# bf16 parts of queries and keys by subtraction on TensorE, weights on 128 partitions, three quads of heads whole

## The chip, the cores and the metric

One Trainium2 chip, the same program on 8 of its cores, each with its own data. The metric is device time in microseconds (us) of the slowest core; lower is better. Each core has TensorE (PE, its weight load is PEld), VectorE (DVE), ScalarE (ACT), GpSimd (POOL) and SyncE (SP). Each takes its instructions in a fixed order, and semaphores tie them together.

## The reference

One transformer layer over 2,048 tokens of width 128, in float32: causal attention with 16 heads of 8, then a gated feed-forward of inner width 352 whose inputs and weights are rounded to FP4 in blocks of 16.

```python
x = x + attention(layernorm(x), Wq, Wkv, Wo)     # sim -> causal mask -> exp(sim - max) @ v / sum -> @ Wo.T
x = x + ffn(layernorm(x))

def fp4_quant_dequant(x):                        # blocks of 16 along the last dimension
    scale = jnp.maximum(jnp.max(jnp.abs(xb), -1, keepdims=True) / 6.0, 1e-12)
    return _GRID[jnp.searchsorted(_MID, jnp.abs(xb / scale))] * jnp.sign(xb) * scale

def ffn(x):
    h = silu(fp4_linear(x, w_gate)) * fp4_linear(x, w_up)
    return fp4_linear(h, w_down)                 # both operands through fp4_quant_dequant
```

## The kernel before

**Data.** Core c owns the 256 tokens c, c+8, c+16, ..., in two segments of 128. It computes keys and values of all 2,048 tokens itself, in four chunks of 512, and the queries of its own.

**Setup.** The blocks "q", 0, 1, 2, 3 pass through `ln_stats`, `ln_rstd` (GpSimd), `ln_norm`, `x_T` (transposes on TensorE), `proj` and, for the chunks, `proj_v`. The scores need float32 precision from bf16 products, so each block of projected values is split into three bf16 parts: part 1 is the value rounded, part 2 the rounded rest, part 3 the rest of that. ScalarE rounds parts 1 and 2 (L942, L946, L952). The step `rest_1` subtracts part 1 and `part_3` subtracts part 2. VectorE does both for "q" and chunks 0 to 2, GpSimd for chunk 3. The query block is also scaled and split into two half-zero copies by VectorE (L1058). A DMA per product row then spreads a part into the tile `QP` (six for the queries) or `KP` (six for each chunk): 30 transfers of 128 KB, 18 issued by GpSimd (`POOL_SPREADS`), 12 by SyncE. One product over 96 rows (six part pairs of two heads' eight dimensions) gives a score at nearly full precision. Further rows carry the maximum.

**Attention.** Heads form four quads. A run (lo, hi, g) covers the row groups lo to hi (32 own tokens each; 0 to 4 are segment 0, 4 to 8 segment 1) of quad g. The list `RUNS` names seven runs. A unit is the part of a run within one segment, nine in all. For each bank of 512 scores (`score`: TensorE, plus a causal mask product where it is diagonal) VectorE reduces maxima (L1023). When a unit is through, `max` negates them, GpSimd splits them into bf16, and `max_T` (TensorE, ScalarE) writes them into rows of `QP`. Only when all units of a run have that do its `prob` steps start: TensorE computes the transposed scores less the maximum, ScalarE takes the exponential (L932) into one of 12 slots, GpSimd masks diagonal ones (L851), and `pv` multiplies by the values in fp32 into the eighth PSUM bank, which `acc` copies out when the run ends (L938). `out_T` transposes and divides. A segment's output projection waits for all four quads of it.

**Feed-forward.** The weights load with 88 partitions a tile. Quantising a tensor takes nine steps in a row (`quantise`, L772 to L790). There are four jobs of 256 columns for gate and up, two of 176 for down, and per segment two for the input and two for the hidden layer. VectorE does all of them but those that `POOL_JOBS` gives to GpSimd: steps 6 to 8 of the gate and up weights, step 8 of the input and steps 6 to 8 of the hidden layer for segment 0. Segment 1 is ranked urgent, segment 0 comes in between.

**Order.** A planner (`make_orders`) lays out each engine's order ahead of time from a cost for each step, a rank for each kind and a patience for each engine. It also hands out the seven PSUM banks: at most three to scores and two to exponentials at a time. Its orders are fixed in the program, so an engine that comes to a step whose input is late stands still, whatever is behind it. `warm` steps are idle products that keep TensorE busy. The weights' quantisation may start when the last unit's maxima are done (`WEIGHTS_BEHIND`).

Of the kernel before, what the change touches and what calls it, by code (L numbers as in the profile page):

```python
# [25 lines left out]
P = 128  # L26
# [41 lines left out]
W_ROWS = 88  # L68
W_TILES = 2 * INNER // W_ROWS
W_JOBS = W_TILES // 2  # L70
Q_STEPS = 9
WARM_UP = 40
# [4 lines left out]
RUNS = [(0, 2, 0), (0, 4, 3), (0, 4, 1), (0, 8, 2), (2, 8, 0), (4, 8, 1), (4, 8, 3)]  # L77
# [80 lines left out]
def units_of(run):  # L158
# [9 lines left out]
FETCHED, ASKED_AT, FETCH_US = 256, 130, 2.5  # L168
# [8 lines left out]
POOL_DMA_US = 0.8  # L177
# [8 lines left out]
JOBS = [("w", r) for r in range(W_JOBS)] + [("wd", r) for r in range(2)]  # L186
# [6 lines left out]
    "proj_v": (("pe", 1.05), ("act", 0.6)), "part_1": (("act", 0.62),), "part_2": (("act", 0.62),),  # L193
# [12 lines left out]
NO_BANK = {"pv", "warm", "down"}  # L206

IN_ORDER = {"f_stats", "f_rstd", "f_norm", "load", "counts", "ln_stats", "ln_rstd", "ln_norm", "proj", "rest_1", "part_2", "part_3", "max"}

BANK_SHARE = {"score": 3, "prob": 2}  # L210
# [8 lines left out]
def whole_in_bank(b):  # L219

    return b in SPLIT_ON_VEC[1:]


def stages(step):

    kind, *a = step
    if kind == "score":
        u, j = a
        bank = score_banks(u)[j]
        return ("pe", 0.215 + 0.107 * sum(diag for *_, diag, _ in bank)), ("vec", 0.62)  # L230
    if kind == "pv":
        return ("pe", QUAD * max(prob_width(*a) / 2400, 4 * ISSUE_EACH)),
    if kind == "prob":
        run, kt, _ = a
        heads, n = heads_at_once(run, kt), prob_width(run, kt)
        on_pe = ("pe", heads * max(n / 2400, 4 * ISSUE_EACH))
        return (on_pe, ("act", 0.08 + heads * n / 1200)) + ((("pool", 0.25),) if on_diagonal(run, kt) else ())
    if kind == "quant":
        job, i = a
        by = quant_engine(job, i)  # L240
        return (by, QUANT_US[job[0]][i] * (1 if by == "vec" else 1.9)),
# [8 lines left out]
    if kind == "proj":  # L250
        if a[0] == "q":
            return ("pe", 0.6), ("vec", 0.68)
        return ("pe", 1.05), ("act", 0.6 if whole_in_bank(a[0]) else 1.1)
    if kind in ("rest_1", "part_3"):
        return ("vec" if a[0] in SPLIT_ON_VEC else "pool", 0.66 if a[0] in SPLIT_ON_VEC else 1.18),
# [3 lines left out]
def drained_by(step):  # L259

    if step[0] == "proj" and whole_in_bank(step[1]):
        return ("rest_1", step[1]), "vec"
    if step[0] in ("score", "out_T", "out_proj", "gate_up", "down") or step == ("proj", "q"):
        return step, "vec"
    return step, "act"


def needs(step, eng):
# [19 lines left out]
    if kind == "proj" and a[0] == "q" and eng == "pe":  # L288
        return after("x_T", "q") + after("load_w", extra=LOAD_LATENCY)
    if kind == "counts" and a[0] == 0:  # L290
        return after("load_w", extra=LOAD_LATENCY)
    if kind == "spread" and eng != "dma":
        b, r = a
        part = (Q_PARTS if b == "q" else K_PARTS)[r]
        first = ("part_1" if b == "q" else "proj", b)
        part_there = [(first, "act", 0.0)] if part == 0 else after(("part_2", "part_3")[part - 1], b)
# [37 lines left out]
    if kind == "warm":  # L334
        return {"start": [], "x": after("out_proj", SEGS - 1), "h": after("gate_up", SEGS - 1, 0)}[a[0]]
    chain = {"ln_rstd": "ln_stats", "ln_norm": "ln_rstd", "x_T": "ln_norm", "proj": "x_T", "proj_v": "x_T", "part_1": "proj",
             "part_2": "rest_1", "part_3": "part_2", "out_T": "acc", "out_proj": "attn_T", "f_stats": "out_proj",
             "f_rstd": "f_stats", "f_norm": "f_rstd", "max_T": "max"}
    if kind == "rest_1":
        return [(("part_1" if a[0] == "q" else "proj", a[0]), "act", 0.0)]  # L340
# [12 lines left out]
def all_steps():  # L353
    steps = [(kind, b) for kind in ("load", "ln_stats", "ln_rstd", "ln_norm", "x_T", "proj", "rest_1", "part_2", "part_3")
# [3 lines left out]
    steps += [("qp_zero",), ("ones",), ("load_w",), ("load_wf",), ("part_1", "q"), ("w_T", 0), ("w_T", 1), ("wd_T",)]  # L358
# [25 lines left out]
def rank(step):  # L384
# [23 lines left out]
    if kind in ("load_w", "qp_zero", "ones"):  # L408
# [129 lines left out]
def bass_preln_attention_fp4_ffn(nc, x_keys, x_own, w_attn, w_gate_up, w_down, out):  # L538
# [12 lines left out]
    tanh_no, silu_no = numbers("act", "gate_up"), numbers("vec", "gate_up")  # L551

# [5 lines left out]
    for eng in ("act", "vec"):  # L558
        drains = [users_by_drain[s, eng] for s in orders[eng] if (s, eng) in users_by_drain]
        drain_no.update({s: (eng, i + 1) for i, s in enumerate(drains)})  # L560

    with ExitStack() as ctx:
# [15 lines left out]
        wgu_in = sb("wgu_in", [W_ROWS, W_TILES, D], F32)  # L578
# [6 lines left out]
        head_scale = sb("head_scale", [P, 2], F32)  # L585
# [9 lines left out]
        qk_rest = sb("qk_rest", [P, blocks_n, CHUNK], F32)  # L595
# [732 lines left out]
```

## Time and profile before

| | |
|---|---|
| median of 3 runs | 115.22 us (115.08 to 115.5) |
| profiled execution, its own time | 114.28 us |
| its span on the slowest core | 112.5 us (cores: 110.7 to 112.5) |
| granted TensorE clock, mean | 0.970 on that core, 0.985 on the others |
| last maximum of the scores | at 69.44 us |
| last accumulator copied | at 92.77 us |

The span runs from a core's first to its last instruction; the execution's time includes what lies around it (1.78 us here). A clock of 1.00 is 2.4 GHz, of 0.50 is 1.2 GHz. Busy times of neighbouring instructions overlap a little at their ends, so a start-to-start distance is what one of a row costs. L12 is line 12 of the kernel.

### The profile page before, as it was taken

How to read it: one execution, taken by the hardware profiler on the slowest of the kernel's cores; microseconds unless marked ns; L12 is line 12 of the kernel's file. 1: busy time of each engine (PE TensorE's matmuls, PEld its weight loads, DVE VectorE, ACT ScalarE, POOL GpSimd, SP SyncE). 2: the span in 40 equal slices, each digit the busy share in tenths (PEclk: the TensorE clock that was granted, in tenths of full speed). 3: DMA queues.
4: the chain of work that ended last, by engine and by line, in shares of the span. 5: the costliest groups of instructions: out<-in, count | busy, mean ns of one | idle time of the engine just before them, and what ended most of it. 6: DMA issues, size and time to landing. Idle time of an engine off the chain costs nothing.

```text
span 112.5 us, 5387 instructions; the slowest of 8 cores (110.7 to 112.5 us)
## 1 busy us (share of the span) xinstructions
PE 97.8 (87%) x2262; PEld 78.0 (69%) x2262; DVE 95.1 (85%) x297; ACT 67.3 (60%) x154; POOL 61.4 (55%) x182
## 2 busy tenths in 40 slices
PE   2959899989996998999999899979809996939996
PEld 2948677648764686668767568858709785929995
DVE  4829999779999999999999999999991471998941
ACT  3970538655607892799877968999924653102220
POOL 7465999769955564435720434899940560206400
PEclk9999999999999999999999999999985599999999
DMA  2996076887530000000000000000000000000010
GB/s 54 177 301 179 7 229 200 259 249 210 163 99 0 6 9 0 6 6 0 6 6 0 6 0 6 9 9 0 6 3 0 6 6 0 6 0 0 0 29 23
DMA packets 4011, 6.39 MB, mean 57 GB/s; under 512 B 635, under 2 KB 2683, under 8 KB 3987
## 3 DMA queue, kind: packets, MB, share of 16 engines
q1 hardware_dynamic: 2835, 3.16, 9.8%
q0 software_dynamic: 864, 2.36, 7.0%
q10 hardware_dynamic: 288, 0.52, 2.5%
q8 instruction: 18, 0.29, 1.0%
q14 instruction: 6, 0.05, 0.2%
HBM read 1.98 MB, written 0.13 MB: 19 GB/s over the span
## 4 chain that ended last, share of the span: by engine, by line
DVE 60%; PE 19%; DMA 9%; POOL 8%; issue 3%; SPq 0%; ACT 0%; POOLq 0%
DVE part_max L1023 39%; DMA x_sb<-x_keys 6%; PE ps L1128 6%; POOL rstd L860 3%; PE ps L1206 3%; DVE q_a L779 3%; DMA KP<-parts 3%; DVE q_m L784 2%; DVE q_scale L772 2%; POOL QP L882 2%; PE ps L1259 2%; PE ps L1274 2%; DVE q_m L782 2%; PE ps L1179 2%; POOL KP L882 1%
## 5 line engine op out<-in xcount | busy, mean ns | idle before, releaser
L1023 DVE TENSOR_REDUCE part_max<-ps 128x1 f32<-128x512 f32 (+1 forms) x73 | 44.0, 673 | 0.6 <-PE ps L1163 0.6
L932 ACT ACTIVATE probs<-ps 128x512 f32<-128x512 f32 (+9 forms) x100 | 39.5, 468 | 6.1 <-PE ps L1206 2.9
L1179 PE MATMUL ps<-QP,KP 128*32 128x256 bf16 (+14 forms) x672 | 30.5, 259 | 0.1
L1158 PE MATMUL ps<-KP,QP 128*32 128x512 bf16 (+1 forms) x320 | 27.1, 359 | 0.6 <-DMA KP<-parts 0.5
L851 POOL TENSOR_SCALAR_AFFINE_SELECT probs<-probs 128x64 f32<-128x64 f32 (+1 forms) x76 | 18.4, 255 | 12.5 <-ACT probs L932 11.0
L1206 PE MATMUL ps<-probs,V 128*9 128x128 f32 (+14 forms) x672 | 25.1, 258 | 0.0
L1128 PE MATMUL ps<-ident_b 128*128 128x128 bf16 x310 | 21.4, 227 | 2.0 <-POOL ident_b L838 2.0
L1179 PEld LDWEIGHTS ps<-QP,KP 128*32 128x32 bf16 x672 | 18.2, 98 | 5.7 <-DVE part_max L1023 1.0
L1128 PEld LDWEIGHTS ps<-ident_b 128*128 128x128 bf16 x310 | 19.8, 103 | 2.9 <-POOL ident_b L838 2.0
L1206 PEld LDWEIGHTS ps<-probs,V 128*9 128x9 f32 x672 | 15.7, 93 | 3.1
L1158 PEld LDWEIGHTS ps<-KP,QP 128*32 128x32 bf16 x320 | 9.8, 95 | 3.5 <-issue 0.8
L1163 PE MATMUL ps<-strip_mask,ident_b 128*32 128x256 bf16 x128 | 8.6, 272 | 0.0
L882 POOL DMA_DIRECT2D KP<-parts x14 | 7.5, 538 | 1.0 <-ACT parts L946 1.0
L786 POOL TENSOR_TENSOR q_a<-q_a,q_m 88x256 f32<-88x256 f32 (+1 forms) x6 | 4.1, 691 | 5.1 <-DVE q_m L784 5.1
L895 POOL CAST neg_parts<-neg_max 128x4 bf16<-128x4 f32 (+1 forms) x9 | 2.1, 229 | 8.4 <-DVE neg_max L1030 8.4
L982 ACT CAST QP<-ps 3x512 bf16<-3x512 f32 (+1 forms) x9 | 4.8, 530 | 2.7 <-PE ps L1234 2.6
L905 POOL TENSOR_SCALAR f_var_eps<-f_mean_var 128x1 f32<-128x1 f32 x2 | 0.5, 227 | 9.5 <-DVE f_mean_var L1090 9.5
L1225 PE MATMUL ps<-xn_T,wa 128*128 128x512 f32 (+1 forms) x10 | 5.1, 594 | 0.2
L860 POOL TENSOR_TENSOR rstd<-var_eps,minus_half 128x4 f32<-128x4 f32 (+1 forms) x5 | 5.0, 1003 | 0.4
L1219 PE MATMUL ps<-ident,xn 128*128 128x128 f32 x18 | 3.6, 295 | 1.8 <-DVE xn L1051 1.8
L946 ACT CAST parts<-qk_rest 128x512 bf16<-128x512 f32 x5 | 3.1, 618 | 3.3 <-DVE qk_rest L719 1.4
L1219 PEld LDWEIGHTS ps<-ident,xn 128*128 128x128 f32 x18 | 2.3, 140 | 3.7 <-DVE xn L1051 2.3
(105 smaller groups left out, 148.9 us busy)
## 6 DMA issues: line engine op xcount, KB each, us to landing
KP<-parts POOLq DMA_DIRECT2D x14, 128.0 KB, 2.9
KP<-parts SPq DMA_DIRECT2D x10, 128.0 KB, 3.1
x_sb<-x_keys SPq DMA_DIRECT2D x3, 256.0 KB, 7.1
QP<-parts POOLq DMA_DIRECT2D x4, 128.0 KB, 2.6
wgu_in<-w_gate_up SPq DMA_DIRECT2D x1, 352.0 KB
wa<-w_attn ACTq DMA_DIRECT2D x1, 256.5 KB, 3.2
x_sb<-x_keys ACTq DMA_DIRECT2D x1, 256.0 KB, 7.3
QP<-parts SPq DMA_DIRECT2D x2, 128.0 KB, 2.9
```

The costliest lines, as they stand in the source:

```text
L851: nc.gpsimd.affine_select(out=newest, in_=newest, compare_op=ALU.is_ge, fill=0.0, base=CORES - 1, pattern=[[0, heads], [CORES, SUB]], chan ...
L860: nc.gpsimd.tensor_tensor(rstd[:, k, 0:t], var_eps[:, k, 0:t], minus_half[:, 0:t], ALU.pow).then_inc(rstd_done, 1)
L882: pool.dma_start(dst[r:MAX_ROW:PRODUCTS], parts[:, block_no(b), which[r]]).then_inc(qk_spread_2[b], 16)
L932: nc.scalar.activation(probs[:, i % P_RING, 0:n], ps[:, bank_of[step], 0:n], ACT.Exp).then_inc(prob_done, 1)
L1023: ins = nc.vector.tensor_reduce(maxima[:, slots[0]:slots[-1] + 1:slots[-1] - slots[0] or 1], pieces, AX_X, ALU.max)
L1128: pe.matmul(ps[:, ACC_BANK, OWN:OWN + P], ident_b[:], ident_b[:], start=True, stop=True, skip_group_check=True)
L1158: mm = pe.matmul(ps[GROUP * h:GROUP * (h + 1), slot, col:col + w], QP[:, 2 * g + k, head, GROUP * r:GROUP * (r + 1)], KP[:, 2 * g + k, k0: ...
L1163: mm = pe.matmul(ps[GROUP * h:GROUP * (h + 1), slot, col - STRIP:col], ident_b[:, 0:GROUP], strip_mask[:], start=False, stop=True, skip_gr ...
L1179: mm = pe.matmul(tile[c:c + GROUP, k * w:(k + 1) * w], KP[:, pair, kt * P + c:kt * P + c + GROUP], QP[:, pair, :, subs.start * SUB:subs.st ...
L1206: mm = pe.matmul(ps[rows:rows + DH + 1, ACC_BANK, end - n:end], V1[:, kt, g * QUAD + h, :], probs[:, i % P_RING, h % heads * n:(h % heads ...
L1219: mm = pe.transpose(bank[:, t * P:(t + 1) * P], xn[:, block_no(a[0]), t], ident[:])
L1225: mm = pe.matmul(bank[:, 0:w], wq if a[0] == "q" else wk, xn_T[:, n, 0:w], start=True, stop=True)
```

## The change

1. **Splitting.** The projection stays in its PSUM bank. VectorE or ScalarE rounds it into part 1. TensorE multiplies part 1 by minus the identity into the same bank, which leaves the rest; that is rounded into part 2, subtracted in the same way, and rounded into part 3. GpSimd and `rest_1` drop out; of the 15 roundings VectorE has the eight in `CASTS_ON_VEC`, ScalarE seven.
2. **Query scaling** moves ahead of the projection: VectorE scales the query weights into two half-zero copies, and two products fill the bank.
3. **Weights** load over 128 partitions: two jobs of 352 columns for gate and up, one of 352 for down. The transposes follow (five whole tiles and two halves of 64 rows).
4. **Runs.** Six, three of them whole quads; the last one is the whole quad 1. Nine units as before.
5. **Placement.** 13 spreads on GpSimd, 17 on SyncE. The input and hidden-layer quantisations are all on VectorE. The weights' quantisation may start one unit earlier. Up to six banks for scores. The planner has other costs, ranks and patiences, and plans the weights' transposes 1.5 us later than it expects their inputs (`W_SLACK`).

```diff
-W_ROWS = 88
-W_TILES = 2 * INNER // W_ROWS
-W_JOBS = W_TILES // 2
+W_TILES = 2 * INNER // P
+W_LEFT = 2 * INNER - W_TILES * P
+W_JOBS = 2
 Q_STEPS = 9
+W_SLACK = 1.5
 WARM_UP = 40
 WARM_STEP = 3
 DOWN_ROWS = HALF // 2
 DOWN_TILES = INNER // DOWN_ROWS
 
-RUNS = [(0, 2, 0), (0, 4, 3), (0, 4, 1), (0, 8, 2), (2, 8, 0), (4, 8, 1), (4, 8, 3)]
+RUNS = [(0, 2, 3), (2, 4, 3), (0, 8, 0), (0, 8, 2), (4, 8, 3), (0, 8, 1)]
 UNITS = [(max(lo, s * GROUPS), min(hi, (s + 1) * GROUPS), g) for lo, hi, g in RUNS for s in range(SEGS)
          if lo < (s + 1) * GROUPS and hi > s * GROUPS]
 SETUPS = ("q", *range(CHUNKS))
-SPLIT_ON_VEC = ("q", 0, 1, 2)
-WEIGHTS_BEHIND = len(UNITS) - 1
-POOL_JOBS = {"w": (6, 7, 8), "wd": (), "x": (8,), "h": (6, 7, 8)}
+CASTS_ON_VEC = (("q", 2), (0, 0), (0, 2), (1, 0), (1, 1), (1, 2), (2, 0), (2, 1))
+WEIGHTS_BEHIND = len(UNITS) - 2
+POOL_JOBS = {"w": (6, 7, 8), "wd": (), "x": (), "h": ()}
 
 ACT_LOADS = (1,)
-POOL_SPREADS = (("q", 0), ("q", 1), ("q", 4), ("q", 5), (0, 0), (0, 3), (0, 4), (0, 5), (1, 0), (1, 3), (1, 5), (2, 1),
-        (2, 2), (2, 3), (2, 5), (3, 0), (3, 1), (3, 2))
+POOL_SPREADS = (("q", 2), ("q", 4), ("q", 5), (0, 3), (0, 4), (0, 5), (1, 2), (1, 3), (1, 4), (2, 1), (2, 2), (2, 3), (2, 4))
...
-BANK_SHARE = {"score": 3, "prob": 2}
+BANK_SHARE = {"score": 6, "prob": 2}
...
 def drained_by(step):
 
-    if step[0] == "proj" and whole_in_bank(step[1]):
-        return ("rest_1", step[1]), "vec"
-    if step[0] in ("score", "out_T", "out_proj", "gate_up", "down") or step == ("proj", "q"):
+    if step[0] == "proj":
+        return ("part_3", step[1]), cast_engine(step[1], 2)
+    if step[0] in ("score", "out_T", "out_proj", "gate_up", "down"):
         return step, "vec"
...
+        slack = W_SLACK if kind in ("w_T", "wd_T") else 0.0
+        return [need for job in jobs for need in after("quant", job, Q_STEPS - 1, extra=slack)]
...
-PATIENCE = {"pe": 0.21, "act": 0.24, "vec": 0, "pool": 0, "sp": 0.48, "dma": 0.27}
-
-RANK = {"score": -1.89, "max": -15.35, "ffn": 119.59, "weights": 32.7, "setup": (-24.19, -23.66, -9.68, -14.61, -1.34),
-        "proj_v": 98.07, "pv_lag": -26.41}
+PATIENCE = {"pe": 0.2403, "act": 0.4337, "vec": 0.0976, "pool": 0.1523, "sp": 0.1002, "dma": 0.2563}
+
+RANK = {"score": 39.8257, "max": -47.0346, "ffn": 95.5641, "weights": 62.1175, "setup": (-26.2676, -28.0551, -3.5352,
+        -14.8919, 2.1982), "proj_v": 125.9998, "pv_lag": -46.3038}
...
+        def wait_cast(eng, b, part):
+
+            step = ("proj", "part_2", "part_3")[part], b
+            by, n = cast_no[step]
+            eng.wait_ge(cast_done[step[0]][by], n)
+
+        def cast(eng, copy, step):
+
+            kind, b = step
+            part = ("proj", "part_2", "part_3").index(kind)
+            if kind == "proj":
+                eng.wait_ge(shared_filled, filled(step))
+            else:
+                eng.wait_ge(rest_filled, rest_no[step] + 1)
+            copy(parts[:, block_no(b), part], ps[:, bank_of["proj", b]]).then_inc(cast_done[kind][cast_engine(b, part)], 1)
...
+                elif kind == "q_scaled":
+
+                    vec.wait_ge(wq_cleared, 1)
+                    vec.wait_ge(w_loaded, 16)
+                    for head in range(2):
+                        cols = slice(head * P // 2, (head + 1) * P // 2)
+                        nc.vector.tensor_scalar(wq_heads[:, head, cols], wq[:, cols], DH ** -0.5, None,
+                                                ALU.mult).then_inc(wq_scaled, 1)
...
+                elif kind in ("part_2", "part_3"):
+
+                    b, part = a[0], ("part_2", "part_3").index(kind)
+                    wait_cast(pe, b, part)
+                    pe.wait_ge(idents_ready, 2)
+                    pe.matmul(ps[:, bank_of["proj", b]], minus_ident_b[:], parts[:, block_no(b), part], start=False, stop=True,
+                              skip_group_check=True).then_inc(rest_filled, 1)
...
+                            pe.wait_ge(wq_scaled, 2)
+                            for head in range(2):
+                                mm = pe.matmul(bank[:, head * OWN:(head + 1) * OWN], wq_heads[:, head], xn_T[:, n, 0:OWN],
+                                               start=(head == 0), stop=True, skip_group_check=True)
+                        else:
                             pe.wait_ge(w_loaded, 16)
-                        mm = pe.matmul(bank[:, 0:w], wq if a[0] == "q" else wk, xn_T[:, n, 0:w], start=True, stop=True)
...
-                        for r in range(half):
-                            mm = pe.transpose(bank[:, r * W_ROWS:(r + 1) * W_ROWS], wgu_in[:, a[0] * half + r],
-                                              ident[0:W_ROWS, 0:W_ROWS])
+                        for r in range(TILES * a[0], min(W_TILES, TILES * (a[0] + 1))):
+                            mm = pe.transpose(bank[:, r % TILES * P:(r % TILES + 1) * P], wgu_in[:, r * P:(r + 1) * P], ident[:])
+                        if a[0] == 1:
+
+                            k0, c0 = W_TILES * P, W_TILES % TILES * P
+                            for half in range(2):
+                                rows = slice(half * W_LEFT, (half + 1) * W_LEFT)
+                                mm = pe.matmul(ps[rows, b, c0:c0 + W_LEFT], wgu_in[rows, k0:k0 + W_LEFT], ident[rows, rows],
+                                               start=True, stop=True, skip_group_check=True)
```

## Rows read from the trace of the kernel before

**Rows 1.** The page: busy time of each engine, share, instructions.
```profile
PE 97.8 (87%) x2262; PEld 78.0 (69%) x2262; DVE 95.1 (85%) x297; ACT 67.3 (60%) x154; POOL 61.4 (55%) x182
```

**Rows 2.** Busy time by stretch (PE, PEld, DVE, ACT, POOL), granted clock, DMA share.
```profile
10.00:15.00 5.00, 4.34 (x51) 3.34 (x49) 4.93 (x24) 1.72 (x3) 4.58 (x8) 1.00 0.26 68
20.00:25.00 5.00, 4.51 (x48) 2.97 (x49) 3.64 (x8) 3.08 (x6) 3.55 (x8) 1.00 0.84 251
50.00:60.00 10.00, 9.99 (x290) 7.44 (x284) 9.97 (x18) 8.65 (x23) 4.53 (x22) 1.00 0.01 3
69.50:81.00 11.50, 10.77 (x422) 9.01 (x414) 11.29 (x47) 11.30 (x29) 10.99 (x27) 1.00 0.02 6
81.00:84.40 3.40, 0.00 (x0) 0.00 (x0) 3.29 (x8) 1.15 (x4) 1.75 (x3) 0.83 0.01 2
84.40:90.10 5.70, 5.63 (x75) 4.82 (x79) 2.06 (x11) 3.46 (x8) 1.52 (x5) 0.50 0.01 3
92.80:112.50 19.70, 15.67 (x202) 14.70 (x202) 12.86 (x65) 3.78 (x12) 3.79 (x8) 1.00 0.03 8
```

**Rows 3.** The chain that ended last: start, duration, what.
```profile
19.63 3.04 DMA KP<-parts
...
42.69 0.17 DVE neg_max L1030
...
69.44 0.17 DVE neg_max L1030
...
92.77 0.28 ACT acc_sb L938
```

**Rows 4.** Groups of instructions: count, busy us, mean ns, idle before them.
```profile
L1023 DVE TENSOR_REDUCE part_max<-ps 128x1 f32<-128x512 f32 (+1 forms) x73 | 44.0, 673 | 0.6 <-PE ps L1163 0.6
L932 ACT ACTIVATE probs<-ps 128x512 f32<-128x512 f32 (+9 forms) x100 | 39.5, 468 | 6.1 <-PE ps L1206 2.9 <-PE ps L1179 2.1
...
L851 POOL TENSOR_SCALAR_AFFINE_SELECT probs<-probs 128x64 f32<-128x64 f32 (+1 forms) x76 | 18.4, 255 | 12.5 <-ACT probs L932 11.0
...
L719 DVE TENSOR_TENSOR qk_rest<-ps,parts 128x512 f32<-128x512 f32 x3 | 2.0, 674 | 0.0
```

**Rows 5.** Busy time by stretch of L932, the exponentials, alone.
```profile
69.50:81.00 11.50, 10.64 (x26) 1.00 0.02 6
81.00:93.00 12.00, 4.24 (x11) 0.72 0.01 3
```

**Rows 6.** In order of time, first chunk of keys: start, duration, count.
```profile
15.38 0.58 ACT L952 CAST parts<-ps 128x512 bf16<-128x512 f32 x1 [1.22 <-PE ps L1225]
...
18.54 0.69 DVE L728 TENSOR_TENSOR parts<-qk_rest,parts 128x512 bf16<-128x512 f32 x1
```

**Rows 7.** TensorE in order of time, with idle time before.
```profile
23.45 0.40 PE L1158 MATMUL ps<-KP,QP 128*32 128x512 bf16 x4
23.67 0.30 PE L1163 MATMUL ps<-strip_mask,ident_b 128*32 128x256 bf16 x4
...
75.44 0.39 PE L1206 MATMUL ps<-probs,V 128*9 128x128 f32 x8
75.66 0.31 PE L1179 MATMUL ps<-QP,KP 128*32 128x160 bf16 x8
...
84.47 1.05 PE L1286 MATMUL ps<-ident,wd_in 128*88 128x128 f32 x4 [3.48 <-DVE wd_in L790]
```

**Rows 8.** ScalarE in order of time, first exponentials of a long run.
```profile
45.74 1.55 ACT L932 ACTIVATE probs<-ps 128x512 f32<-128x512 f32 x3 [0.68 <-PE ps L1179]
```

**Rows 9.** VectorE in order of time, the end of the kernel.
```profile
95.59 0.29 DVE L1084 TENSOR_TENSOR x<-ps,x_q 128x128 f32<-128x128 f32 x1 [1.47 <-PE ps L1246]
...
98.18 0.35 DVE L772 TENSOR_REDUCE q_scale<-fx 128x4 f32<-128x64 f32 x2
...
100.13 0.35 DVE L790 TENSOR_TENSOR fx<-q_a,q_scale 128x64 f32<-128x64 f32 x2
...
107.84 0.33 DVE L790 TENSOR_TENSOR hg<-q_a,q_scale 128x176 f32<-128x176 f32 x1
```

More of the change, by code:

```diff
@@ L105, in spread_queue, with cast_engine @@
     return "pool" if (b, r) in POOL_SPREADS else "sync"
+def cast_engine(b, part):
+    return "vec" if (b, part) in CASTS_ON_VEC else "act"
 def score_banks(u):
@@ L183 @@
             "h": (0.29, 0.15, 0.16, 0.30, 0.21, 0.21, 0.29, 0.29, 0.29),
[2 rows of a table removed]
[L186 removed]
+            "w": (0.47, 0.16, 0.2, 0.48, 0.31, 0.31, 0.47, 0.47, 0.47)}
+JOBS = [("w", r) for r in range(W_JOBS)] + [("wd",)]
 JOBS += [(name, m, half) for name in "xh" for m in range(SEGS) for half in range(2)]
@@ L229, in stages @@
         bank = score_banks(u)[j]
-        return ("pe", 0.215 + 0.107 * sum(diag for *_, diag, _ in bank)), ("vec", 0.62)
+        return ("pe", 0.215 + 0.107 * sum(diag for *_, diag, _ in bank)), ("vec", 0.6)
     if kind == "pv":
@@ L353, in all_steps @@
 def all_steps():
-    steps = [(kind, b) for kind in ("load", "ln_stats", "ln_rstd", "ln_norm", "x_T", "proj", "rest_1", "part_2", "part_3")
+    steps = [(kind, b) for kind in ("load", "ln_stats", "ln_rstd", "ln_norm", "x_T", "proj", "part_2", "part_3")
              for b in SETUPS]
@@ L551, in bass_preln_attention_fp4_ffn @@
     tanh_no, silu_no = numbers("act", "gate_up"), numbers("vec", "gate_up")
+    rest_no = numbers("pe", "part_2", "part_3")
+    cast_no = {}
+    for kind in ("proj", "part_2", "part_3"):
+        for eng in ("act", "vec"):
+            cast_no.update({s: (eng, i + 1) for s, i in numbers(eng, kind).items()})
     step_done, drain_no = {}, {}
@@ L667, in wait_drained @@
                 eng.wait_ge(prob_done, prob_no[step] + 1)
+            elif step[0] == "proj":
+                wait_cast(eng, step[1], 2)
             else:
@@ L697, in quant_views @@
             else:
-                data, rows = hg[:, job[1], job[2] * HALF:(job[2] + 1) * HALF], P
+                data = hg[:, job[1], job[2] * HALF:(job[2] + 1) * HALF]
             n, k = data.shape[-1], JOBS.index(job)
-            small = [q_scale[0:rows, k, j, 0:n // BLOCK] for j in range(3)]
-            return data, q_a[0:rows, k, 0:n], q_m[0:rows, k, 0:n], small, rows, n // BLOCK
-        def split_by(b):
-            return "vec" if b in SPLIT_ON_VEC else "pool"
-        def split_count(b):
-            return sum(split_by(k) == split_by(b) for k in SETUPS[:block_no(b) + 1])
@@ L731, in wait_rest @@
-        def wait_rest(eng, b):
-            if whole_in_bank(b):
-                wait_drained(eng, ("proj", b))
-            else:
-                same = [k for k in SETUPS if split_by(k) == split_by(b) and not whole_in_bank(k)]
-                eng.wait_ge(rest_done[split_by(b)], same.index(b) + 1)
+            small = [q_scale[:, k, j, 0:n // BLOCK] for j in range(3)]
+            return data, q_a[:, k, 0:n], q_m[:, k, 0:n], small, n // BLOCK
         def wait_part(eng, b, part):
@@ L883, in _ @@
                                    parts[:, block_no(b), which[r]]).then_inc(qk_spread_2[b], 16)
-                elif kind in ("rest_1", "part_3"):
-                    split(pool, nc.gpsimd, step)
                 elif kind == "quant":
@@ L990, in _ @@
                     elif kind == "w_T":
-                        last = nc.scalar.copy(wgu_T[:, a[0] * INNER:(a[0] + 1) * INNER], src[:, 0:INNER])
+                        cols = slice(0, CHUNK) if a[0] == 0 else slice(CHUNK, 2 * INNER)
+                        last = nc.scalar.copy(wgu_T[:, cols], src[:, 0:cols.stop - cols.start])
                     else:
@@ L1306, in by_partition, with gate_up_by_partition @@
         return np.ascontiguousarray(np.swapaxes(tiles, -3, -2))
+    def gate_up_by_partition(w):
+        whole = by_partition(w[:W_TILES * P].reshape(W_TILES, P, D)).reshape(P, W_TILES * D)
+        left = np.concatenate([w[W_TILES * P:, :W_LEFT], w[W_TILES * P:, W_LEFT:]])
+        return np.ascontiguousarray(np.concatenate([whole, left], axis=1))
     x = np.asarray(L0_attn_x).reshape(N, D)
```

142 lines of the change are left out of this document (46 added, 96 removed), and 2 rows, old and new, of the table QUANT_US.

## The prediction, made before the result was known

> **What bounds the kernel now.** I began with the page's busy times. VectorE and TensorE both stand near nine tenths, ScalarE at 60% [rows 1], so the shares decide nothing and I went on by stretch. In the setup (10 to 15 us) VectorE is busy 4.93 of 5 us, and between 50 and 60 us it is busy 9.97 of 10, with TensorE beside it at 9.99 [rows 2]. The chain says the same: from the landing of the first chunk's keys (issued at 19.63, 3.04 us long) to the last maximum at 69.44 it is nearly all maximum reductions on VectorE, and it passes a copy of sums by ScalarE at 92.77 [rows 3]. The groups give the size: 73 reductions hold VectorE 44.0 us, about 0.60 each net of the overlap of their ends, with 0.6 us idle before all of them together [rows 4].
>
> Then the bound changes hands. After 69.5 us VectorE works for 14.7 us almost alone on the feed-forward weights, and TensorE, in its fixed order, stands at the first weight transpose: 3.48 us idle before 84.47 [rows 7]. In that stretch it does nothing, and in the one behind it (84.4 to 90.1) its granted clock is 0.50, the 1.2 GHz level, against 1.00 before the stop [rows 2]. ScalarE still owed 4.24 us of exponentials at 81 us [rows 5]. From the last accumulator's copy (92.77) to the end of the span (112.5) are 19.7 us: residual, normalisation, quantisation, gate, up and down. Four parts therefore price the change: the start of the scores, how fast exponentials are eaten meanwhile, the stop, and this tail.
>
> **Setup.** Removed from VectorE: four subtractions from the projection, four for the third part, one scaling: nine of 512 columns at 0.674 [rows 4], 6.1 us. Added: eight casts out of PSUM, a form which VectorE does not run in this trace. The nearest rows are the reduction of as many PSUM columns (0.60) and the subtraction out of PSUM (0.674); I take 0.64, together 5.1 (4.8 to 5.4). Two scalings of 64 columns and a small memset in place of another cost 0.4. Net 0.6 us less (0.3 to 0.9). The Trainium skill (VectorE: DVE Perf Modes, section Why PSUM operands drop a tier) says that an fp32 operand in PSUM keeps VectorE in its slowest mode. That speaks against hoping that a one-input cast beats the subtraction, which ran in 0.674 here; by its table (120 cycles and 512 at 0.96 GHz) eight casts would be an estimated 5.3 us and the net 0.4.
>
> The path through one chunk gets shorter too. Now the first cast starts at 15.38 and the third part ends at 19.23 [rows 6], 3.85 us. Three casts of 0.6 and two TensorE products of about 0.3 (512 columns come every 0.22 [rows 7], plus the drain) are 2.5 us. That would give 1.3 us. Its start could also come earlier, since the query block no longer waits for VectorE, and GpSimd issues 13 spreads and not 18 and splits nothing. I put the first reduction 1.3 us earlier, near 22.2. VectorE, full through the setup, can't pass all of it on: of its 1.36 us idle from 20 to 25 us [rows 2] I count half. The last maximum then comes at 69.5 - 0.6 - 0.6 = 68.3 (67.6 to 69.4). The ten new products and their 2.4 us on TensorE lie mostly in setup slots that now hold fillers.
>
> **The middle: who feeds ScalarE.** Both lists of runs hold 73 reductions, 100 exponentials and 34,816 columns; only their order differs. The exponentials take 39.5 us [rows 4], 0.58 per 512 columns. TensorE spends 0.22 us on a bank of scores, 0.11 on its mask, 0.22 on four fp32 value products [rows 7], and by columns 0.22 on the products ahead of an exponential: 0.44 per 512. Checked on before from the first exponential of the long run, 45.74 [rows 8], to 69.5: 23.8 us less 35 banks (7.7), 14 masks (1.5) and 1.3 of transposes leave 13.3 us, thus 17.6 us of exponentials. The trace has 18.6 there (39.5, less 14.9 [rows 5], less 6.0 for the 5,248 columns of three short runs ahead of it). So TensorE sets that pace.
>
> In the new order only 2,304 columns (2.6 us) are there before a whole quad's maxima, 24 banks in. 24 x 0.62 = 14.9 from 22.2 is 37.1, plus two late casts 38.3, plus the 3.05 us which before needs from a maximum (42.69) to an exponential (45.74) [rows 3, 8]: 41.3. To 68.3 that is 27.0 us; less 39 banks (8.6), 17 masks (1.9) and 1.2 of transposes it is 15.3, or 20.2 us of exponentials. So 39.5 - 2.6 - 20.2 = 16.7 remain at the last maximum. With neither late casts nor a slow handover the quad starts at 38.7 and 14.1 remain. I take 15.3. Before had 14.9. The last accumulator's copy then starts at 68.3 + 15.3 + 2.4 = 86.0 (84 to 87.7); 2.4 is a maxima copy (0.6), an accumulator's (0.4), the last value products (0.4) and weight copies that don't fit beside (1.0). The same sum for before is 86.8; that it was 92.77 is the price of the stop and the low clock, 6.0.
>
> **Weights.** Four jobs on 88 partitions and two halves become two jobs and one, 352 columns wide: nine steps three times, not six. By the width (0.33 for 176 columns [rows 9]) the wide steps are 0.5 and the double-rate ones 0.25, an estimated 6.9 us for VectorE; now it is busy for 14.7 with them and with three attention outputs. With blocking by GpSimd I allow 10: ready near 78.5, seven us before they are needed. The stop at 84.47 then has no reason. If TensorE's order still puts the transposes too early, up to 3.5 us come back.
>
> **The tail.** The last run is now a whole quad. It ends both segments' attention, so the first segment's residual, normalisation and quantisations, done before 92.77 until now, all fall behind it. VectorE is busy 12.86 us of the last 19.7 [rows 2]. Its idle time lies at the front, up to 95.59, and behind the last quantisation at 107.84 + 0.33 [rows 9], where nothing can go; what is between is under 0.5. So what joins is added in full: output 0.2, residual, statistics, normalisation (each about 0.3 [rows 9]) 1.1, the input's 18 steps 2.3 (98.18 to 100.48 [rows 9]), and six hidden-layer steps taken from GpSimd, 1.7. Sum 5.3. GpSimd no longer slows VectorE beside them, minus 0.4; a hole of up to 1.3 may open where the first segment's gate waits for TensorE. I take 25.0 us (24.3 to 26.3).
>
> **Sum.** 86.0 + 25.0 = 111.0 against 112.5: 1.5 us less. The profiled execution took 114.28, 1.78 around its span, and the median of runs is 115.22; the difference is carried to it: 113.7.
>
> **The rivals.** 0.45 for the forecast, 112.3 to 114.6 (faster, at its upper edge the same).
> - The last whole quad costs more than the stop gave, 0.22. Break-even is an accumulator's copy at 112.5 - 25.0 = 87.5, when 16.8 us of exponentials remain, which the pessimistic handover nearly gives (16.7). With that and the open hole: 87.6 + 26.2 = 113.8, time 116.5. For it: the few columns ready early. Against it: spare TensorE time in setup.
> - TensorE keeps ScalarE full, since six banks of scores may be ahead and not three, 0.15: 13 remain, 83.6, with a tail of 24.3 107.9, time 110.6.
> - GpSimd becomes the bound of the last run, 0.10: it is busy 10.99 of 11.5 us now [rows 2]. 24 masks at 0.255 [rows 4] and six weight steps near 1.0 are 12 of some 17 us, so it fits; badly ordered it costs 1.3: time 115.0, the same. The Trainium skill (SBUF — State Buffer, the part on the shared port pair) has one of VectorE and GpSimd block the other for a whole instruction, so that wider steps block longer; no row here shows a 352-column one.
> - The shorter split gives nothing, as VectorE is full, and the stop stays in part (1 us), 0.08: last maximum 69.0, 112.7, time 115.4, the same.
>
> **The numbers.** A measurement of this kernel tells about 0.5% (0.6 us) from no change. Faster: the forecast but for 0.05, the full feed, and some luck in the third and fourth (0.06), 0.62. Slower: 0.22. Same: 0.16. The range goes from the full feed with a half us more to the costly quad: 110.0 to 116.5.
>
> **What would show it.** The first score reduction near 22.2 and the last maximum near 68.3; no idle time of TensorE before the down weights' transpose and no half clock behind it; weights ready near 78.5; the last accumulator's copy near 86.0; 25 us behind it, with VectorE nearly full from the residual to the last hidden step. I am wrong if the reductions starve (two last maxima past 70), if over 17 us of exponentials are left at the last maximum, or if the tail is under 23 or over 27.

## The result, and the profile after

The changed kernel takes 118.91 us (median of 4 runs, 117.82 to 119.53) where the kernel before takes 115.15 (114.59 to 115.5): a ratio of 1.032, 95% interval 1.023 to 1.041. It is slower. The forecast was 113.7 us and faster; the time lies above its range. The profiled execution took 118.66 us, its span is 116.7 on the slowest core (113.6 to 116.7). Medians, here and below, are over all runs of a kernel, while ratios leave out its slow runs (one die long at a lower clock, or the time over 1.5% above the fastest), which leaves the kernel with 18 fillers left out a single run of four (114.47 us) and no ratio.

Milestones, as medians over the eight cores of one profiled execution (core to core they differ by 1 to 3 us, mostly by when the reductions begin; a tail runs from the last accumulator copy to the end of the span):

| us | first reduction | last maximum | last accumulator copy | tail | span |
|---|---|---|---|---|---|
| before | 22.83 | 68.80 | 91.59 | 19.67 | 111.25 |
| after | 22.77 | 68.16 | 86.38 | 28.46 | 115.10 |
| forecast against before | -1.3 | -1.1 | -6.8 | +5.3 | -1.5 |
| measured | -0.1 | -0.6 | -5.2 | +8.8 | +3.9 |

The page of the changed kernel (core 5), engines and the granted clock in fortieths of the span, answers to [rows 1]:

```profile
PE 100.2 (86%) x2078; PEld 73.7 (63%) x2078; DVE 90.8 (78%) x280; ACT 63.9 (55%) x149; POOL 52.1 (45%) x174
...
PEclk9999859999999999999999999999999995589999
```

The half clock has not gone, it has moved behind the last accumulator copy. The same core by stretch, answering to [rows 2] (busy PE, PEld, DVE, ACT, POOL, granted clock, DMA):

```profile
79.00:84.40 5.40, 4.30 (x141) 2.92 (x133) 1.60 (x5) 5.40 (x16) 5.00 (x19) 1.00 0.01 3
84.40:87.80 3.40, 3.27 (x153) 2.72 (x142) 0.00 (x0) 2.36 (x8) 3.40 (x11) 1.00 0.02 5
...
92.00:98.00 6.00, 1.50 (x15) 1.29 (x16) 5.27 (x40) 0.73 (x3) 1.61 (x4) 0.83 0.00 0
98.00:102.00 4.00, 4.00 (x25) 3.87 (x23) 2.13 (x10) 0.80 (x3) 0.00 (x0) 0.50 0.00 0
```

```profile
87.80:116.70 28.90, 20.66 (x219) 18.80 (x219) 17.68 (x94) 5.32 (x16) 2.66 (x6) 0.88 0.02 6
```

Before, 81.0 to 84.4 was empty for TensorE and the clock behind it 0.50 [rows 2]. Now TensorE works up to the last copy at 87.83, at clock 1.00, and ScalarE is fed. But the tail holds 17.68 us of VectorE's work in 28.90, where it was 12.86 in 19.70 [rows 2]: 4.8 us more work, and 4.4 us more idle time (11.2 against 6.8). TensorE in order of time shows where that comes from; it answers to [rows 7] (a bracket is the idle time before, and who ended it):

```profile
87.72 0.64 PE L1266 MATMUL ps<-ident,wd_in 128*88 128x128 f32 x4
...
90.48 0.69 PE L1222 MATMUL ps<-wa,attn_T 128*128 128x128 f32 x4 [0.22 <-ACT attn_T L952]
...
91.93 0.51 PE L1089 MATMUL ps<-ident_b 128*128 128x128 bf16 x6
96.94 0.45 PE L1226 MATMUL ps<-ident,fx 128*128 128x128 f32 x1 [4.50 <-DVE q_a L758]
97.18 1.16 PE L1089 MATMUL ps<-ident_b 128*128 128x128 bf16 x9
98.14 2.66 PE L1235 MATMUL ps<-wgu_T,fxq_T 128*128 128x176 f32 x8
...
102.08 1.74 PE L1235 MATMUL ps<-wgu_T,fxq_T 128*128 128x176 f32 x8
...
109.34 3.18 PE L1089 MATMUL ps<-ident_b 128*128 128x128 bf16 x54
112.39 0.64 PE L1242 MATMUL ps<-ident,hg 128*88 128x128 f32 x4
```

The down weights' transposes (L1266) wait for nothing now. The output projections of both segments (L1222, four products) stand behind the last copy; in the kernel before, segment 0's two stood at 86.70, ahead of the copy at 92.77. L1089 are the idle products that `warm` steps issue to keep TensorE busy. Ahead of the input's transpose there are six; then TensorE stands for 4.50 us, its clock falls to the 1.2 GHz level, and the first gate products take 2.66 us for eight. VectorE's rows are the other side, and answer to [rows 9]:

```profile
93.07 0.35 DVE L1055 TENSOR_SCALAR fx<-x,f_mean_var,f_rstd 128x128 f32<-128x128 f32 x1 [0.63 <-POOL f_rstd L885]
...
97.97 0.36 DVE L769 TENSOR_TENSOR fx<-q_a,q_scale 128x64 f32<-128x64 f32 x2
100.00 0.34 DVE L1065 SCALAR_TENSOR_TENSOR th<-th,ps 128x176 f32<-128x176 f32 x1 [1.67 <-ACT th L924]
...
109.55 0.29 DVE L1075 TENSOR_TENSOR y_sb<-ps,x 128x128 f32<-128x128 f32 x1 [2.04 <-PE ps L1250]
109.75 0.58 DVE L758 SCALAR_TENSOR_TENSOR q_a<-hg,q_scale 128x176 f32<-128x176 f32 x2
...
114.45 0.29 DVE L1075 TENSOR_TENSOR y_sb<-ps,x 128x128 f32<-128x128 f32 x1 [1.95 <-PE ps L1250]
```

Three idle times are new: 0.63 us for the normalisation's reciprocal root on GpSimd, 1.67 us for the slow gate products, and 2.04 us because segment 1's last addition (L1075) stands in VectorE's order in the middle of segment 0's hidden quantisation and waits for the down products.

**Why there are six fillers only.** The program drops each `warm` step labelled "start" once a value product has run (`if a[0] != "start" or not values_seen`). The planner of the changed kernel placed 36 steps of that label between the output projection and the input's transpose; all are dropped, and only two of another label remain (six products). In the kernel before 17 were dropped there and 15 were of the other label: 45 products.

### The profile page after: what moved, and what is told of

It reads as the page before. It is cut to its first block, busy times and chain, and to the rows that moved or that the text cites. A ratio compares the mean times of both kernels' runs of the same rounds, so it can differ in the third digit from the quotient of the medians.

```text
span 116.7 us, 5003 instructions; the slowest of 8 cores (113.6 to 116.7 us)
## 1 busy us (share of the span) xinstructions
PE 100.2 (86%) x2078; PEld 73.7 (63%) x2078; DVE 90.8 (78%) x280; ACT 63.9 (55%) x149; POOL 52.1 (45%) x174
## 4 chain that ended last, share of the span: by engine, by line
PE 55%; DVE 24%; DMA 7%; POOL 4%; issue 4%; ACT 3%; SPq 0%; ACTq 0%
DVE part_max L985 15%; PE ps L1167 12%; PE ps L1140 11%; PE ps L1089 9%; PE ps L1119 8%; DMA x_sb<-x_keys 7%; PE ps L1235 3%; ACT probs L910 2%; PE ps L1250 2%; POOL rstd L840 2%; PE ps L1199 2%; PE ps L1187 2%; PE ps L1124 2%; DVE parts L688 2%; DVE xn L1013 1%
## 5 line engine op out<-in xcount | busy, mean ns | idle before, releaser
L1140 PE MATMUL ps<-QP,KP 128*32 128x256 bf16 (+15 forms) x608 | 28.7, 262 | 1.0 <-DVE part_max L985 0.9
L831 POOL TENSOR_SCALAR_AFFINE_SELECT probs<-probs 128x32 f32<-128x32 f32 (+1 forms) x88 | 20.2, 248 | 17.6 <-ACT probs L910 16.2
L1167 PE MATMUL ps<-probs,V 128*9 128x128 f32 (+15 forms) x608 | 24.5, 261 | 0.1
L1089 PE MATMUL ps<-ident_b 128*128 128x128 bf16 x241 | 19.1, 246 | 2.0 <-POOL ident_b L817 2.0
L1089 PEld LDWEIGHTS ps<-ident_b 128*128 128x128 bf16 x241 | 17.8, 113 | 3.1 <-POOL ident_b L817 2.0
L1140 PEld LDWEIGHTS ps<-QP,KP 128*32 128x32 bf16 x608 | 14.9, 96 | 7.3 <-DVE part_max L985 1.5
L1167 PEld LDWEIGHTS ps<-probs,V 128*9 128x9 f32 x608 | 13.6, 91 | 4.3 <-ACT acc_sb L916 0.3
L932 ACT COPY xn_T<-ps 128x512 f32<-128x512 f32 (+1 forms) x5 | 2.7, 542 | 8.2 <-PE ps L1187 8.2
L688 ACT CAST parts<-ps 128x512 bf16<-128x512 f32 x7 | 4.1, 586 | 5.3 <-PE ps L1199 2.5
L688 DVE CAST parts<-ps 128x512 bf16<-128x512 f32 x8 | 5.2, 688 | 0.6 <-PE ps L1199 0.6
L1199 PE MATMUL ps<-xn_T,wa 128*128 128x512 f32 x8 | 5.2, 743 | 0.0
```

The source lines that it names most:

```text
L688: copy(parts[:, block_no(b), part], ps[:, bank_of["proj", b]]).then_inc(cast_done[kind][cast_engine(b, part)], 1)
L831: nc.gpsimd.affine_select(out=newest, in_=newest, compare_op=ALU.is_ge, fill=0.0, base=CORES - 1, pattern=[[0, heads], [CORES, SUB]], chan ...
L1089: pe.matmul(ps[:, ACC_BANK, OWN:OWN + P], ident_b[:], ident_b[:], start=True, stop=True, skip_group_check=True)
L1140: mm = pe.matmul(tile[c:c + GROUP, k * w:(k + 1) * w], KP[:, pair, kt * P + c:kt * P + c + GROUP], QP[:, pair, :, subs.start * SUB:subs.st ...
L1167: mm = pe.matmul(ps[rows:rows + DH + 1, ACC_BANK, end - n:end], V1[:, kt, g * QUAD + h, :], probs[:, i % P_RING, h % heads * n:(h % heads ...
L1199: mm = pe.matmul(bank, wk, xn_T[:, n], start=True, stop=True, skip_group_check=True)
```

## The experiments

Theory A, formed on these rows: the changed code is sound, what loses is the tail's order. Segment 0's feed-forward lies behind the last run, the fillers are missing, and some of the fillers and one addition stand in the way at the end. Every time below is a median, and every ratio is to the kernel before, run on the same chip. There are three sets of runs of before: at 115.29 us for the first three experiments and the one called "the stop alone", at 115.17 for the one with 18 fillers left out, the old runs, segment 0 ahead and GpSimd's share, at 114.75 for the last three kernels.

**Fillers back** (changed kernel; up to 24 of the dropped steps run behind the output projection).

```diff
+projected = projected or kind == "out_proj"
...
 if a[0] != "start" or not values_seen:
     idle(WARM_STEP)
+elif projected and fillers < 24:
+    fillers += 1
+    idle(WARM_STEP)
```

> The changed kernel, with 24 of the filler steps that it skips put back between the output projection and the first transpose of the feed-forward. Theory A (TensorE's 4.5 us idle there costs the full clock, and the clock the gate products): the granted clock stays at 1.00 from 92 to 102 us, the first eight gate products take 1.43 us and not 2.66, and the time falls by 1.2 to 2.0 us, to 117.3. Theory B (VectorE's own work sets the tail): the products get faster and the time stays within 0.5 us of 118.9.

Measured: 116.65 us, ratio 1.015 (1.010 to 1.019); tail 26.26 where it was 28.46, nothing else moved. TensorE on core 4:

```profile
89.84 4.53 PE L1089 MATMUL ps<-ident_b 128*128 128x128 bf16 x78
...
95.59 1.43 PE L1240 MATMUL ps<-wgu_T,fxq_T 128*128 128x176 f32 x8
```

The gate products are back to 1.43 us. The dropped fillers cost 2.2 us; 78 idle products are worth that.

**Segment 1's addition ahead of segment 0's** (changed kernel, without the fillers).

```diff
+vec_order.remove(("down", SEGS - 1))
+vec_order.insert(vec_order.index(("down", 0)), ("down", SEGS - 1))
```

> The changed kernel with one step moved in VectorE's order: the last addition of segment 1 stands behind segment 0's quantisation and not in its middle. Theory A (VectorE's 2.04 us of waiting ahead of that addition lies on the path to the end): the time falls by 2.0 us, to 116.9. Theory B (the wait is covered by TensorE's work): no change beyond 0.5 us.

Measured: 118.42 us, 1.030 (1.021 to 1.039), tail 28.52: no gain. VectorE and TensorE on core 4:

```profile
108.85 0.58 DVE L772 TENSOR_TENSOR hg<-q_a,q_scale 128x176 f32<-128x176 f32 x2
109.35 0.28 DVE L1078 TENSOR_TENSOR y_sb<-ps,x 128x128 f32<-128x128 f32 x1
113.69 0.29 DVE L1078 TENSOR_TENSOR y_sb<-ps,x 128x128 f32<-128x128 f32 x1 [4.05 <-PE ps L1253]
```

```profile
108.62 3.18 PE L1092 MATMUL ps<-ident_b 128*128 128x128 bf16 x54
111.64 0.60 PE L1245 MATMUL ps<-ident,hg 128*88 128x128 f32 x4
```

The 2.04 us hole has closed and the hidden values are done by 109.4, but the transposes start at 111.64: TensorE is in 54 fillers, placed ahead of them for the time that the planner expected. The hole in VectorE had not been what set the end. Here theory A was wrong, and B, that TensorE's work covers the wait, fits.

**Both edits.**

> Both edits of e1 and e2. Theory A: the savings add, 3.3 to 4.0 us, to 115.2, as long as before; the tail behind the last accumulator is then 25.2 us, as forecast. Theory B: neither counts, 118.9. If they overlap, between the two, near 116.5.

Measured: 117.32 us, 1.017 (1.008 to 1.026), the same as with the fillers alone: the savings do not add, and theory A missed by 2 us. Three cores have a tail of 26.20 to 26.24 us, as in the first experiment. The others are near 27, and they alone fall to the half clock between the last copy and the fillers (on core 3 the granted clock is 0.50 from 90 to 92 us, on core 0 it is 1.00).

**Both, and 18 of those 54 fillers left out.**

> The kernel with the fillers put back and segment 1's addition ahead of segment 0's, with six of the eighteen filler steps ahead of the last transposes left out (18 of 54 products of 3.18 us, so 1.06 us less). Theory A (TensorE's own fillers hold the last transposes once the addition is out of their way): tail 25.9 us for 26.9, time 116.3 against 117.3 us. Rival: what holds the transposes is the quantisation on VectorE: no change, 117.3 us within 0.3.

```profile
106.31 2.17 PE L1097 MATMUL ps<-ident_b 128*128 128x128 bf16 x36
108.38 0.65 PE L1255 MATMUL ps<-ident,hg 128*88 128x128 f32 x4
```

Measured: 115.78 us (four runs, 114.47 to 117.15) beside 115.17, too scattered for a verdict on the time. The profile is clearer: six of eight cores have a tail of 25.25 to 25.27, a full 1.0 less, which is what 18 products cost (the other two have 26.13 and 27.60). With both faults mended the tail is near the 25.0 us that were forecast, and still 5.6 us longer than before, while the copy had come only 5.2 us earlier. So no gain over the kernel before shows: the joined work itself is as long as the stop was.

**The stop alone** (the kernel before, where only the planner expects the weights 1.5 us later; no new code).

```diff
+slack = 1.5 if kind in ("w_T", "wd_T") else 0.0
+return [need for job in jobs for need in after("quant", job, Q_STEPS - 1, extra=slack)]
```

> The kernel before, its planner told only to expect the weights 1.5 us later, so that TensorE's order has the weight transposes behind the last value products. The output projection of segment 0 moves behind them as well. Theory A (the stop cost 6 us, but the feed-forward of segment 0 then falls into the tail and takes 7 to 8 us back): last accumulator at 86 us, a tail of 27 to 28 us, the time 115 to 117. Theory B (the stop alone was the loss): 109.2.

Measured: 115.83 us, 1.006 (1.002 to 1.009): accumulator copy at 86.56 (5.0 us earlier), tail 27.06 (7.4 us longer). The median core is 2.3 us slower by this; the time, which goes by the slowest core, is less so, as the cores lie closer together (113.1 to 114.0 us). TensorE on core 7, and GpSimd:

```profile
86.69 0.64 PE L1287 MATMUL ps<-ident,wd_in 128*88 128x128 f32 x4
...
108.49 1.07 PE L1267 MATMUL ps<-ident,hg 128*88 128x128 f32 x4 [3.90 <-POOL hg L791]
```

```profile
107.86 0.93 POOL L791 TENSOR_TENSOR hg<-q_a,q_scale 128x176 f32<-128x176 f32 x2
```

With the old code and nothing but the order changed, the same exchange: the stop goes, and segment 0's output projection, which had stood just behind the weights' transposes, goes into the tail, together with the gate and up weights' transposes. So the stop was the price of having segment 0 out of the tail. Taking it away won nothing.

**The old runs in the new code** (three quads split again, weights one unit later as before, fillers back; segment 0 still in the tail).

```diff
-RUNS = [(0, 2, 3), (2, 4, 3), (0, 8, 0), (0, 8, 2), (4, 8, 3), (0, 8, 1)]
-WEIGHTS_BEHIND = len(UNITS) - 2
+RUNS = [(0, 2, 0), (0, 4, 3), (0, 4, 1), (0, 8, 2), (2, 8, 0), (4, 8, 1), (4, 8, 3)]
+WEIGHTS_BEHIND = len(UNITS) - 1
```

In this kernel and in all later variants of the changed one the idle products behind the very last step are left out as well.

> The changed kernel with the runs of exponentials and the weights' place of the kernel before (three quads give way to the seven runs), 24 fillers after the last segment's output projection; segment 0's feed-forward still stands in the tail. Theory A (segment 0's feed-forward in the tail is the loss, the quads themselves are not): last accumulator copy 86 to 87 us, tail 26 to 27 us, time 115.0 to 116.2 us, no different from the kernel with the fillers put back (116.6). Rival B (the quads' shape or the weights' early place is the loss): last copy before 85.5 us or a tail under 25 us, time under 114.5 us.

Measured: 115.39 us, 1.008 (1.002 to 1.015), copy at 86.10, tail 25.61. Beside 1.015 for the fillers alone that is at most a small gain, and the intervals overlap: whole quads are not what loses, and splitting them is not what wins, while segment 0 stays behind.

**Segment 0 ahead of the last value products.** One number of the planner more.

```diff
-"ffn": 95.5641
+"ffn": 0.0
```

> As the one before, but segment 0's output projection, normalisation and input quantisation are ordered ahead of the last value products, during the last run, so that only segment 1's stand in the tail. Theory A: last accumulator copy 86 to 88 us (the output projection of segment 0 costs TensorE under 1 us ahead of it), tail 20 to 22 us, time 109 to 111.5 us, faster than both kernels by 4 us or more. Rival B (the tail is long for something else in the changed kernel, or segment 0's work stops the last run as the 3.48 us stop did before): last copy at 90 us or later, or tail 25 us or more; time 114 to 117 us.

Measured: 111.49 us, ratio 0.968 (0.960 to 0.976). The copy stays at 86.38, the tail is 21.75. In its trace (core 1) segment 0's output projection starts at 81.05, ahead of the last copy at 86.72. That is the test of theory A: 3.9 us, from the place of segment 0's output projection, normalisation and input quantisation, and from what the planner reorders with them (segment 0's gate products now come ahead of segment 1's).

**And GpSimd's share as before** (the count of fillers also starts anew behind each input transpose).

```diff
-POOL_JOBS = {"w": (6, 7, 8), "wd": (), "x": (), "h": ()}
+POOL_JOBS = {"w": (6, 7, 8), "wd": (), "x": (8,), "h": (6, 7, 8)}
```

> As the kernel with segment 0's feed-forward ahead of the last value products, with GpSimd given the quantisation pieces that it has in the kernel before (one of nine of the inputs, three of nine of the hidden values), so that this differs from the kernel before only in the queries' and keys' parts, the weights' quantisation over 128 partitions and the slack of its plan. Theory A: last copy 86 to 88 us, tail 19.5 to 21 us, time 108.5 to 111 us; the share given to GpSimd is worth 0 to 1 us against the kernel that has all of it on VectorE. Rival B: as there, 114 us or more.

Measured: 109.40 us, ratio 0.953 (0.946 to 0.960), tail 20.26: GpSimd's quantisation pieces and those few more fillers together are worth 1.5 us of tail (I had said 0 to 1 for the pieces). Run again beside the next two:

> The same kernel as the one with segment 0's work ahead of the last value products and GpSimd's share kept, once more on the chip of these two runs: 109.4 us within 0.6, tail 20.3 us.

Measured: 109.26 us, ratio 0.951 (0.944 to 0.957), tail 20.23. This kernel beats both.

**The same order in the old code** (the kernel before with the slack and `"ffn": 0.0`).

> The kernel before, with only its order changed: 1.5 us of slack for the weights' transposes, and segment 0's output projection, normalisation and input quantisation ordered ahead of the last value products. None of the change's new code (three casts on ScalarE and VectorE, weights over 88 partitions) is in it. Theory A (the order is what counts, the queries' and keys' parts are worth the 0.1 to 0.6 us that the changed kernel's front shows): last accumulator copy 86.5 to 87.5 us, tail 19.7 to 21 us, time 109.3 to 111.3 us. Rival (the new parts and the lighter weights carry the gain, since they free VectorE and GpSimd for segment 0's work in the last run): last copy at 88 us or later or a tail of 22 us or more, time 112 us or more.

Measured: 114.13 us, ratio 0.995 (0.990 to 0.999). The rival is right here: the tail is 19.70 as hoped, but the copy comes at 89.56. TensorE on its core 1, the slowest, and VectorE's last weight step:

```profile
84.25 0.61 PE L1287 MATMUL ps<-ident,wd_in 128*88 128x128 f32 x4 [2.49 <-DVE wd_in L791]
...
99.24 2.60 PE L1260 MATMUL ps<-wgu_T,fxq_T 128*128 128x176 f32 x8
```

```profile
83.76 0.34 DVE L791 TENSOR_TENSOR wd_in<-q_a,q_scale 128x176 f32<-128x176 f32 x1
```

In the best kernel the last such step, now 352 columns wide, starts 6.2 us earlier, and nothing waits for it (its core 1):

```profile
77.60 0.53 DVE L771 TENSOR_TENSOR wd_in<-q_a,q_scale 128x352 f32<-128x352 f32 x1
```

From 69.5 to 84.4 VectorE is busy there for 10.49 us, in the old code 14.61. So the new code, with the planner's costs and the fillers that belong to it, is worth 4.9 us (109.26 against 114.13 on one chip), but only in an order that uses it. Not all of that is lighter work: in the old code three of the eight cores, the slowest among them, have a tail of 21.3 to 21.4 us and not 19.7, with eight gate products in 2.60 us (the second row; on core 2 in 1.43). The median core is 3.4 us longer (109.85 against 106.46), and that is the earlier copy. No run tells the code's parts apart; the rows point to the weights over 128 partitions.

**Two quads whole, the last split** (the best kernel with other runs).

```diff
+RUNS = [(0, 2, 3), (2, 4, 3), (0, 4, 1), (0, 8, 0), (0, 8, 2), (4, 8, 3), (4, 8, 1)]
```

> The kernel with segment 0's work ahead of the last value products and GpSimd's share kept, but with two of the three quads whole (the last one split by segment, so that segment 0's outputs are still done early). Theory A: whole quads cost nothing and win nothing in the middle as long as the last is split: last copy 86 to 87 us, tail 20 to 21 us, time 109 to 110 us, within 0.7 us of the same kernel with none whole. Rival (the whole quads fill the score and probability banks worse): last copy 88 us or later, time 111 us or more.

Measured: 111.65 us, 0.972 (0.965 to 0.979), 2.4 us more than with none whole. I had expected no difference; the rival's figures (copy at 88, 111 us or more) fit. The profile has its copy at 87.97, the first profile of the best kernel (108.98 us) at 86.18. Its median core spans 108.26 us, that of the best kernel 106.46: 0.5 of that ahead of the first reduction (22.94 against 22.41), 0.9 up to the last maximum (47.60 against 46.74), 0.4 on to the copy (17.35 against 16.92), 0.1 in the tail. The other 0.6 are in the slowest core and stay open. That the whole quads fill the banks worse, as the rival says, no run shows by itself.

## Why the prediction was wrong

**The stop and the middle: right in kind, near in size.** The stop and the half clock behind it are gone, as the rows at 87.72 show. At the last maximum 15.3 us of exponentials were to be left. The exponentials alone, by stretch (core 5, last maximum at 70.46):

```profile
70.50:80.00 9.50, 8.38 (x22) 1.00 0.02 5
80.00:88.00 8.00, 6.76 (x20) 1.00 0.02 4
```

That is 15.14. The accumulator's copy came 17.4 us behind the last maximum on this core, forecast 17.7. Its 86.38 in the median looks closer to the forecast 86.0 than it is, since the forecast was built on the slowest core of before (92.77): median against median the copy came 5.2 us earlier and not 6.8, 0.5 of it short at the last maximum and the rest behind it. The rival of the costly last quad (break-even at 87.5) didn't come about through this door: core 5 is past it, with its copy at 87.83, but by its late start.

**Weights.** The down weights were done at 80.1, the rest by GpSimd at 88.9 and not near 78.5, since 32 masks stand between its steps. Nothing waited for them. GpSimd was as near to the bound as the rival had it (5.00 of 5.40 us, then 3.40 of 3.40).

**Setup: half wrong, and half right by luck.** From first reduction to last maximum there are 45.4 us for 46.0, in the medians, which is the 0.6 us of the forecast. But it is one operation, which in the kernel before stood behind the first reductions (core 2):

```profile
23.80 0.68 DVE L728 TENSOR_TENSOR parts<-qk_rest,parts 128x512 bf16<-128x512 f32 x1
```

Now all eight casts are done before the first reduction. The saving over the whole setup was smaller than forecast: nine operations at 0.674 are 6.1 us, eight casts at their mean of 0.688 are 5.5, and with 0.4 for the scalings and the memset 0.2 us are left.

```profile
L985 DVE TENSOR_REDUCE part_max<-ps 128x1 f32<-128x512 f32 (+1 forms) x73 | 44.0, 676 | 0.4 <-PE ps L1124 0.4
...
L688 DVE CAST parts<-ps 128x512 bf16<-128x512 f32 x8 | 5.2, 688 | 0.6 <-PE ps L1199 0.6
```

Eight hold VectorE for 5.2 us net of their overlap and 5.5 by their mean, where I had 5.1 at 0.64 each. The Trainium skill (VectorE: DVE Perf Modes, section Why PSUM operands drop a tier) has an fp32 operand in PSUM keep VectorE in its slowest mode; the estimate by that page's table was 5.3 us, and the trace agrees: a cast takes no less than the subtraction did (0.688 against 0.674). And the first reduction came no earlier. Both kernels on core 2, before (the third row is from the chain that ended last):

```profile
17.24 1.04 POOL L860 TENSOR_TENSOR rstd<-var_eps,minus_half 128x4 f32<-128x4 f32 x1
18.25 2.19 POOL L882 DMA_DIRECT2D KP<-parts  x4
...
18.85 3.01 DMA KP<-parts
```

and after, GpSimd and VectorE:

```profile
17.34 1.04 POOL L840 TENSOR_TENSOR rstd<-var_eps,minus_half 128x4 f32<-128x4 f32 x1
18.41 1.24 POOL L862 DMA_DIRECT2D KP<-parts  x2
```

```profile
13.44 1.28 DVE L688 CAST parts<-ps 128x512 bf16<-128x512 f32 x2
14.63 1.10 DVE L1013 TENSOR_SCALAR xn<-x_sb,mean_var,rstd 128x128 f32<-128x128 f32 x4
...
16.85 1.26 DVE L688 CAST parts<-ps 128x512 bf16<-128x512 f32 x2
```

I had added up the durations of five operations (2.5 us) and left out their queues. The first pair of casts is the query's third part and, from 14.04 on, the first chunk's first; its third part is the last of the second pair. Between them VectorE's order has normalisation work and a cast of the next chunk, so the path took 4.1 us (14.04 to 18.11), not 2.5, and no less than before (3.85 [rows 6]). The last transfer on which the first scores wait left GpSimd at 18.85 and landed at 21.87 before; now it leaves at 18.41, as soon as a reciprocal root of a later chunk is done, and lands at 21.68. Of the 1.3 us 0.2 are left on this core and 0.1 in the medians. That cost the forecast 0.5 us at the last maximum.

**The tail: the step that failed.** It was forecast at 25.0 us, as 19.7 plus 5.3 of joined work, less 0.4, with a hole of at most 1.3. Measured on core 5: 28.9. The work term was right: 4.8 us more VectorE time, forecast 4.9. The term that failed is the hole: 4.4, where 0.4 was counted and 1.3 allowed. I took TensorE for free there because VectorE had been nearly full between residual and last hidden step, and did not ask what TensorE's fixed order would hold in that stretch. The runs give the parts: 2.2 us are the dropped fillers and the half clock that follows, 1.0 are fillers too many ahead of the last transposes. Without both the tail is 25.25. That only six fillers are left, and by which label the others are dropped, can be read in the changed kernel's order.

**The sum.** Slowest core: 116.7 against 111.0, thus 5.7 us. The tail is 3.9 of it; 1.8 are the copy at 87.83 there, as this core began its reductions 2.3 us behind the median. With the tail at 25.25 the kernel ran in 114.47 to 117.15 us, not in 113.7.

**The rivals.** The likeliest one ended at 116.5 through late exponentials; the time went to the other side of the last copy. The full feed, the bound by GpSimd and the kept stop did not come about. (Their chances add up to 0.61 for faster and 0.17 for the same, not 0.62 and 0.16.) What I missed among the rivals is the exchange that the run with the slack shows: a stop that cost 5 us was what let segment 0's work go ahead, and removing it moved more into the tail than it gave.

## What to carry to other kernels

A wait in a fixed order can be what lets other work pass ahead: before counting its removal as a gain, see what stands behind it and where that goes. When work joins the tail, add up not only the engine that is full but the order of each engine that hands work to it, idle products included. And a cheaper piece of code is worth what the order makes of it: nearly the same edits (all but the whole quads) gave +0.8% in the kernel with the old runs and -3.2% once one number of the planner had put segment 0's work ahead (-4.9% with GpSimd's share and a few fillers as well).

## What the runs showed of the hardware

- TensorE's clock after idle time: behind 4.50 us without work the granted clock was 0.50 (1.2 GHz), and eight fp32 products of 176 columns took 2.66 us, with 78 idle products in that place 1.43 us. One idle time does not settle it: in the old code in the order with segment 0 ahead, 1.96 us without work were followed by a granted clock of 0.56 to 0.72 (98 to 101 us) on three cores and of 1.00 on the other five. In the setup of core 5, behind 1.60 us idle and at a clock of 0.50 (14 to 16 us), two projections of 512 columns took 2.04 us; with the clock at 1.00 they took 1.13.
- GpSimd takes 0.79 to 1.19 us for a quantisation step that combines two tensors of 352 columns, VectorE 0.53 to 0.58. The Trainium skill (SBUF — State Buffer, section Who interferes with whom) has an instruction of VectorE with two inputs in SBUF contend with one of GpSimd that reads SBUF; no run here isolates that.
- The core that began its reductions last did so at 22.9 to 25.1 us in the ten profiles with the new setup, at 23.0 to 23.5 in the three with the old one. A late load is not all of it: of the two cores at 25.1, one had its first statistics of the keys' input at 8.98 us, the other at 7.66, as most cores have. The cause stays open.
